# Diagonal causal mask products: the mask as stationary operand, a 64x64 identity as moving operand

**Trace summary.** One profiled execution on the slowest core, in us unless ns is written; L12 is line 12 of the kernel. 1 busy time (PEld: TensorE's weight loads), 2 busy tenths in 40 slices (PEclk: granted clock), 3 DMA queues, 4 the chain that ended last, 5 costly groups with the idle time before them and its releaser, 6 DMA issues.

```text
span 894.4 us, 16444 instructions
## 1 busy us (share of the span) xinstructions
PE 756.0 (85%) x6104; PEld 445.3 (50%) x6104; DVE 643.4 (72%) x1512; ACT 408.3 (46%) x541; POOL 131.0 (15%) x128
## 2 busy tenths in 40 slices
PE   2666976688999999999999999999977651899992
PEld 1642752345555555554555555555544451466661
DVE  4667478587888888888888888888635654266675
ACT  2111112502666666666666666666634220455550
POOL 4103402310000000000000000000104416013333
PEclk9787997855999999999999999999968755899997
DMA  4012401542066311221123212300001103312200
GB/s 140 1 48 60 128 0 51 173 106 49 2 121 107 61 26 33 51 51 36 20 49 51 45 27 33 51 3 3 3 1 48 48 12 130 96 31 73 63 22 23
DMA packets 21897, 46.39 MB, mean 52 GB/s; under 512 B 5545, under 2 KB 14684, under 8 KB 19776
## 3 DMA queue, kind: packets, MB, share of 16 engines
q1 hardware_dynamic: 18912, 38.04, 19.0%
q0 software_dynamic: 2656, 6.31, 2.1%
q10 hardware_dynamic: 256, 1.05, 0.4%
HBM read 28.72 MB, written 15.95 MB: 50 GB/s over the span
## 4 chain that ended last, share of the span: by engine, by line
PE 66%; DVE 18%; issue 6%; ACT 3%; POOL 2%; ACTq 1%; DMA 1%; SPq 1%; POOLq 0%; DVEq 0%
PE ps L741 14%; PE ps L793 13%; PE ps L953 7%; DVE mx L1296 6%; PE ps L766 6%; PE ps L614 6%; PE ps L751 5%; PE ps L972 3%; PE ps L773 3%; PE ps L688 3%; DVE mxb L1296 3%; POOL h_sorted L1588 1%; PE ps L858 1%; PE ps L843 1%; DVE hc L1254 1%
## 5 line engine op out<-in xcount | busy, mean ns | idle before, releaser
L1084 ACT ACTIVATE pT<-ps 128x1024 f32<-128x1024 f32 (+1 forms) x320 | 283.4, 939 | 174.7 <-PE ps L773 126.3
L1296 DVE TENSOR_REDUCE mx<-ps 128x1 f32<-128x512 f32 (+2 forms) x448 | 265.8, 647 | 53.0 <-PE ps L751 32.8
L741 PE MATMUL ps<-ks,qs 64*128 64x512 f32 (+3 forms) x768 | 208.9, 443 | 13.3 <-DVE mx L1296 4.6
L741 PEld LDWEIGHTS ps<-ks,qs 64*128 64x128 f32 x768 | 101.1, 195 | 153.0 <-DVE mx L1296 96.2
L793 PE MATMUL ps<-pT,vs 128*32 128x512 f32 (+3 forms) x1536 | 160.7, 507 | 0.1
L766 PE MATMUL ps<-qs,ks 64*128 64x512 f32 (+3 forms) x768 | 127.7, 390 | 1.2 <-ACT pT L1084 1.2
L1296 DVE TENSOR_REDUCE mxb<-ps 128x2 f32<-128x256 f32 (+2 forms) x192 | 106.8, 598 | 17.9 <-PE ps L751 11.7
L751 PE MATMUL ps<-mask_q,half_b 64*128 64x128 bf16 (+1 forms) x768 | 87.4, 250 | 0.0
L766 PEld LDWEIGHTS ps<-qs,ks 64*128 64x128 f32 x768 | 69.9, 191 | 16.8 <-issue 9.1
L1569 POOL COPY vs<-v_all 128x288 f32<-128x288 f32 x16 | 7.3, 459 | 430.9 <-PE ps L793 430.8
L953 PE MATMUL ps<-w_exp,hT_t 128*128 x140 | 67.6, 606 | 1.5 <-ACT hT_t L1117 1.5
(11 more groups left out here) (194 smaller groups left out, 810.7 us busy)
## 6 DMA issues: line engine op xcount, KB each, us to landing
qs<-q_parts SPq DMA_DIRECT2D x60, 128.0 KB
ks<-k_parts SPq DMA_DIRECT2D x120, 64.0 KB
h_row<-h_sorted SPq DMA_DIRECT2D x35, 128.5 KB, 2.1
q_parts<-part SPq DMA_DIRECT2D x8, 512.0 KB
k_parts<-part SPq DMA_DIRECT2D x8, 512.0 KB
xt<-in_L_attn_x_dram SPq DMA_DIRECT2D x4, 512.0 KB, 4.5
w_exp<-in_L_ffn_expert_wv_dram SPq DMA_DIRECT2D x4, 512.0 KB, 8.7
w_exp<-n_L_ffn_expert_proj_dram SPq DMA_DIRECT2D x4, 256.0 KB, 9.6
```

Source lines behind the costliest of these rows:

```text
L741: last = mm(ps[:, ring_bank(n, 2 * k + r), a * nk:(a + 1) * nk], qs[g][rows(h, KZ), h // 2, t * P:(t + 1) * P], ks[g][rows(h, KZ), h // 2, ...
L1084: A(pT[k % 4][:, 0:w].rearrange("p (r q) -> p r q", r=2), ps[:, pair:pair + 2, 0:w // 2], ACT.Exp, scale=SCALE).then_inc(s_ex, 1)
L1296: V.tensor_reduce(to[:, heads[0] % 2, at:at + m, col], ps[:, ring_bank(n, idx), 0:m * nk].rearrange("p (h k) -> p h k", h=m), AX_X, ALU.ma ...
```

**Old kernel.**

| | before |
|---|---|
| time, median of 3 runs | 896.98 us (896.33 to 901.05) |
| the profiled execution's own time | 896.37 us |
| its span | 894.4 us |
| PE busy | 756.0 us (85%) |
| DVE busy | 643.4 us (72%) |
| ACT busy | 408.3 us (46%) |
| mask products of `max_pair` (L751) | 768, 87.4 us busy, 250 ns mean |
| mask products of `exp_unit` (L773) | 768, 65.7 us busy, 244 ns mean |
| share of L751 and L773 in the chain that ended last | 5% and 3% |

**Reference program.**

```python
def _attn(x, ln_w, ln_b, conv_w, attn_w, proj_w, n_head):
    ...
    scores = jnp.einsum('bqhd,bkhd->bhqk', q, k) / jnp.sqrt(jnp.float32(D))
    causal = jnp.tril(jnp.ones((T, T), dtype=bool))
    scores = jnp.where(causal, scores, jnp.float32(-1e+30))
    p = jax.nn.softmax(scores, axis=-1)
    y = jnp.einsum('bhqk,bkhd->bqhd', p, v).reshape(B, T, C)
    return y @ proj_w
```

**Patch.** Stationary and moving operands of the mask products trade places. The mask's 64 rows (of the transposed mask, so that the product is the same) are loaded as weights, 128 columns wide; a 64x64 identity streams, repeated for each head. Each product now writes 64 columns a head in place of 128: half c writes columns 64c to 64c+63 of the diagonal tile. The number of products, their order and their weight loads' shape (64x128 bf16) stay. The identity constant shrinks from 256 columns to 64, in the constants loaded at the start and in the bf16 copy.

```diff
-C_IDENT, C_HALF, C_MASKQ, C_MASKK = 0, P, 3 * P, 5 * P
-C_COS = 7 * P
+C_IDENT, C_HALF, C_MASKQ, C_MASKK = 0, P, P + 64, 3 * P + 64
+C_COS = 5 * P + 64
...
+    c[:, C_HALF:C_HALF + 64] = (n % 64)[:, None] == np.arange(64)[None, :]
     for a in range(2):
         row = 64 * a + n % 64
-        c[:, C_HALF + P * a:C_HALF + P * (a + 1)] = row[:, None] == n[None, :]
...
-        half_b = sb("half_b", [P, 2, P], BF16)
+        eye_b = sb("eye_b", [P, 64], BF16)
...
                         for r in range(2):
-                            o = ps[:, ring_bank(n, 2 * k + r), 0:m * nk].rearrange("p (h k) -> p h k", h=m)[:, :, nk - P:nk]
-                            last = mm(o, half_b[rows(r, 64), c, :],
-                                      mask_q[rows(r, 64), c, :].unsqueeze(1).broadcast_to([64, m, P]),
+                            o = ps[:, ring_bank(n, 2 * k + r), 0:m * nk].rearrange("p (h k) -> p h k", h=m)
+                            last = mm(o[:, :, nk - P + 64 * c:nk - P + 64 * c + 64], mask_k[rows(r, 64), c, :],
+                                      eye_b[rows(r, 64), :].unsqueeze(1).broadcast_to([64, m, 64]),
                                       start=False, stop=(c == 1), skip_group_check=True)
...
                         for r in range(2):
-                            o = ps[:, pair + r, 0:m * nq].rearrange("p (h q) -> p h q", h=m)[:, :, 0:P]
-                            last = mm(o, half_b[rows(r, 64), c, :],
-                                      mask_k[rows(r, 64), c, :].unsqueeze(1).broadcast_to([64, m, P]),
+                            o = ps[:, pair + r, 0:m * nq].rearrange("p (h q) -> p h q", h=m)
+                            last = mm(o[:, :, 64 * c:64 * c + 64], mask_q[rows(r, 64), c, :],
+                                      eye_b[rows(r, 64), :].unsqueeze(1).broadcast_to([64, m, 64]),
                                       start=False, stop=(c == 1), skip_group_check=True)
```

More of the change, by code:

```diff
@@ L1169, in _ @@
             dve.wait_ge(s_params, 16 * 8)
-            for t, at in ((half_b, C_HALF), (mask_q, C_MASKQ), (mask_k, C_MASKK)):
+            V.tensor_copy(eye_b[:, :], cst[:, C_HALF:C_HALF + 64])
+            for t, at in ((mask_q, C_MASKQ), (mask_k, C_MASKK)):
                 V.tensor_copy(t[:, :, :], cst[:, at:at + 2 * P].rearrange("p (c n) -> p c n", c=2))
```

**Effect.** New time over old: 0.9855, so faster.

The kernel after takes 884.52 us (median of 4 runs, 882.43 to 886.99), against 896.65 us for the kernel before (4 runs): the medians lie 12.1 us apart. The ratio taken over all runs is 0.9855, with a 95% interval of 0.9818 to 0.9892. The profiled run has a span of 882.6 us, against 894.4.

The account below looks back on a forecast made before the run. The prediction took TensorE to set attention's pace: 13 us from two-head and 6 us from one-head mask groups make 19 us, of which 60%, 11 us, reach the end, giving 886 us, range 874 to 896.

Parts of the forecast that it names:

- A mask group with two heads falls by 0.10 us, with one head by half of 0.05: Attention's mask products: a two-head group falls from 0.23 to 0.13 us; a one-head group by at most 0.05, half counted.
- the two-head groups' term: Attention's mask products on TensorE: 128 two-head groups save 0.10 us each, 13 us.
- the one-head groups': Attention's mask products on TensorE: 256 one-head groups save at most 13 us, of which 6 us are counted.
- waits for weights: Where two-head groups follow each other in attention, loads stand back to back, so streaming saved may turn into waiting for weights.
- the masks' own four loads as the floor for one head: In attention's one-head mask groups, the four weight loads stay at 0.11 us and may become the floor.
- 19 us on TensorE: Attention stage: 13 us from two-head and 6 us from one-head mask groups make 19 us saved on TensorE.
- 60% of it reaches the end: Whole kernel: of the 19 us on TensorE 60%, 11 us, come out, the rest going to weight waits and VectorE.
- well under 1: Start of the kernel: the smaller constant saves well under 1 us.
- VectorE's holds, like one of 1.91 us, grow: Attention: VectorE, busy 86% of the stage, gets work sooner but is no faster, so holds like the 1.91 us one grow.
- TensorE sets the pace, busy 59.47 of 60 us: Attention from 480 us on: TensorE is busy 59.47 of 60 us, VectorE 51.49, ScalarE 39.11; waits run mostly through TensorE.
- The rival: TensorE loses its clock: Attention: TensorE, waiting more, loses the full clock; 4% over 420 us would end near 903 us; chance of slower 0.06.

**Why the prediction was right.**

The forecast was 886 us, between 874 and 896; 884.5 was measured. The main cause is the number of columns that the mask products stream: with the operands traded but all 128 columns a head streamed, the kernel took 899.15 us (ratio 1.0017 to the kernel before measured beside it) and 28.74 us a step of attention, exactly the step of the kernel before; with 64 columns a step takes 28.17 us. That fewer columns save time was forecast rightly; sizes on the way were not all right, and that the sum came so near is in part luck.

- *A mask group with two heads falls by 0.10 us, with one head by half of 0.05.* The pieces in the chain of waits did that and more: 0.23 to 0.13 us, and 0.13 to 0.07. But a piece's fall is not the time gained. From one mask group to the next, with a score between them, the cycle fell by 0.05 us with two heads (0.41 to 0.36) and by 0.03 with one (0.42 to 0.39). In the trace the next score's weight load, 0.19 us for a pair, stands between the masks, and its start moved by just as much: 0.05 us earlier with two heads, 0.02 to 0.03 with one. So the two-head groups' term was too large, 13 us where the cycles give 128 x 0.05 = 6, and the one-head groups' a little too small, 6 us where they give 256 x 0.03 = 8. The forecast feared waits for weights; it had the masks' own four loads as the floor for one head, where it is the load of the next score that counts.
- The Trainium skill, "TensorE: Matmul & The Clock Gate", section "The mechanism", says that a weight load overlaps matmuls in flight only where the row groups differ. That agrees with a score's load that begins later the more columns the mask products on its own rows stream (0.12, 0.07 and 0.05 us after the first mask load with 256, 128 and 64 columns); whether it waits for just those products no run shows.
- *19 us on TensorE.* With VectorE's reductions taken over half the columns in both kernels, VectorE is out of the chain of waits, and the change is worth 857.55 - 842.30 = 15.3 us by the time and 1.09 us a step, 17 us in 16 steps: the masks add 1.66 us a step less and the scores 0.61 us more. The term was a little too large.
- *60% of it reaches the end.* The 40% taken off were meant for loads and VectorE together. By the steps 0.57 of the masks' 1.66 us, a third, comes out: 0.6 is taken back by the scores, 0.5 is lost with VectorE's reductions at full length. In 16 steps that is 9 us, where the forecast had 11. The measured 12.1 us has an interval of 9.7 to 16.3 (0.9892 and 0.9818 of 896.65) and, by the two profiles, some 3 us of it come from outside attention, where the forecast counted well under 1. So the sum was near for parts that erred against each other.
- *VectorE's holds, like one of 1.91 us, grow.* On the chain of waits they did not. VectorE's pieces in it fell from 4.9 to 2.8 us a step, and the hold of 1.91 us is gone. In its place stands TensorE's own work, 1.86 us of it, which had run beside the hold. Only the time that the weight loader stood idle for a reduction grew a little, from 7.2 to 7.5 us a step. That VectorE costs the change some of its worth was right (0.57 us a step, against 1.09 with halved reductions); the way that the forecast gave for it shows only in that small part.
- *TensorE sets the pace, busy 59.47 of 60 us.* This was the weakest step. Halving VectorE's reductions alone took the kernel before from 897.85 to 857.55 us, 40 us less, three times what the change gave. The two engines set the step in turn: VectorE, busy 86% of it, held 17% of the chain. The Trainium skill, "Perfetto Trace Analysis", section "Identifying the Most-Contended Engine", says that matmul busy time is not a good measure of how close one is to the engine's limit. The 40 us that lay beside a busy share near 1 agree.
- *The rival: TensorE loses its clock.* It did not happen. The granted clock is 1.00 between 250 and 622 us in both profiles.

What stays open: 7.5 us of the two profiles' 11.8 lie in the thirteen steady steps of attention. Of the rest 1.1 us lie in its first steps, 2.4 us are an earlier start of attention and 0.8 us lie behind its last steps. With the constants as wide as before and the change otherwise whole, the kernel took 888.59 us (ratio 0.9889 against 0.9855, intervals overlapping), and attention's start varied between 182.86 and 186.67 us among eight profiles of kernels that do the same work ahead of it but for the mask constants. The granted clock of the first 182 us was 0.83 before and 0.89 after. Whether the smaller constants, the clock or chance give those 2.4 us isn't settled. Nor is it shown that the 0.6 us that the scores take back are their weight loads alone.

**What to carry to other kernels.**

When a product's operand is an identity or a mask, let the one with fewer columns stream: two operand orders give the same sum, and here a group of four products added 0.23, 0.13 and 0.07 us to the chain with 256, 128 and 64 columns each. Then price the saving by the cycle, from one such group to the next, and not by the group's own share of the chain, since what was hidden behind it (here a weight load of the next product) moves onto the path. And before calling an engine the bottleneck by its busy share, look for the other engine's pieces in the chain of waits, or make that engine's work smaller in one run.

**What the runs showed of the hardware that was not expected.**

- Fewer columns soon pay less. For one head 128, 64 and 32 columns a product gave cycles of 0.42, 0.39 and 0.39 us, and a group of four added 0.13, 0.07 and 0.06 us to the chain. With two heads, where a product still streams 128 and then 64 columns, the step from 64 to 32 a head took the cycle from 0.36 to 0.33 us. The Trainium skill, "TensorEngine Tiling (Array Packing)", section "Instruction Overhead", says that a product of 1 column has the same latency as one of 60. The near-equal pieces at 64 and 32 columns would fit that, but with the weight loads around them these runs do not show a floor of the products themselves.
- The operand that is loaded as weights did not matter: an identity half or the mask, both 64x128 bf16, gave 28.74 us a step. Nor did it matter to the piece added whether a mask's two halves write the same PSUM columns (one head before) or separate ones (two heads after): with 128 columns streamed a group of four added 0.13 us either way.
- Halving the columns of VectorE's reductions, with TensorE's work unchanged, took the kernel before from 28.74 to 26.77 us a step, although TensorE's records had filled 59.47 of 60 us.
